# Token load of the next batch moved ahead of the last stack load in the SyncE queue

### What is the reference?

```python
xn = layernorm(x)                                     # x: 16 x 1024 x 256
q = einsum('bnhd,hed->bnhe', xn by heads, Wq)
attn = softmax(16**0.5 * einsum('bnhe,bmhe->bhnm', q, q))
s = (attn @ q) @ Wp.T + bp                            # 256 x 256
y = relu(xn @ W_fc.T)**2 @ W_proj.T                   # 256 -> 1024 -> 256
spikes = 5 steps: mem = 0.9*mem + y - (mem > 1); count of mem > 1
out = x + s * silu(spikes / 5)
```

### What does the change do?

Before, the stack of the fourth group was loaded at the end of a pass, and the next pass began with the token load. Now the pass begins with the token load of the next batch, and the fourth stack of the present batch comes behind it. In the first pass that stack is loaded ahead of the loop as before. The branch `exact` is a fallback that does not run on these inputs.

```diff
                 def body(b, parity, first, last):
                     if exact:
+                        if not first:
+                            load_stack(b, NG - 1)
                         place_max(b)
-                    elif last:
-                        load_checks()
                     if not last and not first:
                         load_x(b + 1)
+                    if not exact and not first:
+                        load_stack(b, NG - 1)
+                    if last and not exact:
+                        load_checks()
                     if not last and not exact:
                         turn_x(b + 1, 1 - parity)
                     if not first:
...
                     store_out(b, 0)
                     load_again(b, 1)
-                    load_stack(b + 1, NG - 1)
```

### What does the profiler show before the change?

The page is one execution under the profiler, slowest core; times in us unless marked ns, Lnnn a source line. Parts: engine busy times, 40 slices in busy tenths (PEclk is TensorE's granted clock), DMA queues, the critical chain, the costliest instruction groups (busy, mean ns, idle before and its releaser), DMA issues.

```text
span 2644.9 us, 68950 instructions
## 1 busy us (share of the span) xinstructions
PE 2419.8 (91%) x25920; PEld 1010.5 (38%) x25920; DVE 1623.3 (61%) x2444; ACT 1992.6 (75%) x2123; POOL 890.5 (34%) x801
## 2 busy tenths in 40 slices
PE   5999989989899898989989899997998979989997
PEld 2343434433344333433434344343443434434343
DVE  6457656566665566645666466754657656576574
ACT  4787868777787677877778677786877868768785
POOL 5324323243332334313343133432424323243330
PEclk8999999999999999999999999998999999999998
DMA  4112031220312203032120311203112031120300
GB/s 136 25 47 69 18 97 33 63 66 21 84 31 76 56 23 84 26 83 49 30 80 23 98 33 37 78 17 98 33 43 73 18 98 33 53 63 26 106 18 26
DMA packets 128474, 143.51 MB, mean 54 GB/s; under 512 B 81937, under 2 KB 84242, under 8 KB 125714
## 3 DMA queue, kind: packets, MB, share of 16 engines
q1 hardware_dynamic: 127858, 138.61, 19.3%
q10 hardware_dynamic: 288, 0.39, 0.1%
HBM read 89.11 MB, written 34.08 MB: 47 GB/s over the span
## 4 chain that ended last, share of the span: by engine, by line
PE 60%; SPq 15%; DVE 10%; DMA 8%; issue 6%; POOL 1%; ACT 0%; DVEq 0%; POOLq 0%; ACTq 0%
PE acc L717 26%; PE scores L744 13%; SPq L500 11%; PE aux L616 10%; PE aux L607 6%; DMA q_scratch<-q_lo 3%; PE aux L622 3%; DMA x_tok<-x 3%; DVE cnt L1045 2%; SPq L507 2%; DVE r L1028 2%; PE aux L691 1%; DMA out<-x_out 1%; DVE acc_t L1079 1%; DMA c_scratch<-c_row 1%
## 5 line engine op out<-in xcount | busy, mean ns | idle before, releaser
L921 ACT ACTIVATE e<-scores 128x1024 f32<-128x1024 f32 x2048 | 1950.5, 1026 | 598.9 <-PE scores L744 597.5
L717 PE MATMUL acc<-e,v_ones 128*32 128x512 f32 (+1 forms) x10240 | 1042.1, 525 | 16.7 <-DVE acc_t L1058 14.0
L744 PE MATMUL scores<-query_stack,key_stack 49*128 49x512 f16 x4096 | 728.8, 386 | 15.4 <-ACT e L921 7.1
L607 PE MATMUL aux<-xn_t,w_fc 64*128 64x512 f16 x3024 | 489.3, 383 | 148.9 <-DVE r L1028 117.4
L1311 POOL TENSOR_TENSOR r_squared<-r 128x512 f32<-128x512 f32 x256 | 300.9, 1175 | 829.7 <-DVE r L1028 806.3
L717 PEld LDWEIGHTS acc<-e,v_ones 128*32 128x32 f32 x10240 | 271.9, 110 | 495.4 <-issue 384.0
L616 PE MATMUL aux<-w_proj,h_t 64*128 64x256 f16 x6144 | 452.1, 269 | 5.7 <-POOL h_t L1314 2.4
L744 PEld LDWEIGHTS scores<-query_stack,key_stack 49*128 49x128 f16 x4096 | 168.8, 94 | 546.9 <-ACT e L921 391.1
L616 PEld LDWEIGHTS aux<-w_proj,h_t 64*128 64x128 f16 x6144 | 330.8, 94 | 114.0 <-PE aux L616 11.7
L1034 DVE TENSOR_TENSOR h_t<-r 128x512 f16<-128x512 f32 x256 | 341.6, 1335 | 33.8 <-ACT r L899 7.7
L1314 POOL TENSOR_TENSOR h_t<-r_squared,h_t 128x512 f16<-128x512 f32 x256 | 319.5, 1248 | 110.1 <-DVE h_t L1034 95.2
(11 more groups left out here) (78 smaller groups left out, 1047.5 us busy)
## 6 DMA issues: line engine op xcount, KB each, us to landing
key_stack<-q_scratch SPq DMA_DIRECT2D x381, 64.0 KB
query_stack<-q_scratch SPq DMA_DIRECT2D x381, 64.0 KB
x_tok<-x SPq DMA_DIRECT2D x16, 1024.0 KB, 4.8
x_out<-x SPq DMA_DIRECT2D x32, 512.0 KB, 4.1
out<-x_out SPq DMA_DIRECT2D x31, 512.0 KB, 2.7
q_scratch<-q_hi SPq DMA_DIRECT2D x32, 256.0 KB
q_scratch<-q_lo SPq DMA_DIRECT2D x32, 256.0 KB
query_stack<-c_scratch SPq DMA_DIRECT2D x128, 4.0 KB
```

What stands on the lines that cost most here:

```text
L607: return nc.tensor.matmul(bank[:, :], w_fc16[here, x, part, f * P:(f + 1) * P], xn_t16[parity][here, y, part, half * HALF:(half + 1) * HAL ...
L717: ins = nc.tensor.matmul(acc[STRIP * n:STRIP * (n + 1), cols], v_ones[:, j, G * g + n, :], e[:, tile, n % 2, cols], start=j == 0 and low = ...
L744: return nc.tensor.matmul(bank, key_stack[base:base + 49, at, j * P:(j + 1) * P], query_stack[base:base + 49, at, half * HALF:(half + 1) * ...
L921: nc.scalar.activation(e[:, tile % NE, :, :], scores[tile % 2][:, :, :], ACT.Exp, scale=4.0 if exact else SCORE_SCALE).then_inc(s.exp_done, 1)
```

### How fast was the old version?

| | |
|---|---|
| median of 3 runs | 2642.32 us (2638.37 to 2643.18) |
| the profiled execution: its time, its span | 2646.71 us, 2644.9 us |
| TensorE (PE) busy | 2419.8 us, 91% |
| ScalarE (ACT) busy | 1992.6 us, 75% |
| VectorE (DVE) busy | 1623.3 us, 61% |
| GpSimd (POOL) busy | 890.5 us, 34% |
| mean granted TensorE clock | 0.962 |
| token load `x_tok<-x`, 1024 KB, issue to landing | 4.8 us, median of 16 |
| residual load `x_out<-x`, 512 KB, issue to landing | 4.1 us, median of 32 |

### What happened to the run time?

New time over old: 0.984, so faster.

The changed kernel took 2598.12 us (median of 4 runs, 2596.14 to 2602.9) against 2640.35 us for the kernel before, run beside it: a ratio of 0.984, 95% interval 0.982 to 0.986. It is faster by 42 us (1.6%), not by the forecast 105 us, and the time lies outside the forecast range.

A forecast was written before the change was run, and what follows sets the result against it. TensorE sets the pace, stalled through VectorE's token wait in 14 batches. Per batch 5.8 us of wait plus 2.5 us of clock, less 0.8 us for VectorE, gives 7.5 us, 105 us in all: 2537 us, range 2505 to 2570 us.

The forecast's parts named there:

- The clock: TensorE after the token stall: a stall this short should not let it fall to half clock, giving about 2.5 us per batch.
- the saving on the wait: VectorE's wait for the token load, 9.0 us per batch: 5.8 us saved, about 3.2 us left.
- What bounds the kernel: TensorE, busy 91% of the span, waits 8.55 us for the relu behind VectorE's token wait, once per 14 middle batches.
- The earlier issue: SyncE's queue: the token load, ahead of the fourth group's stack, is issued at about 691.4 us, 7.3 us earlier.
- The cost of sharing: DMA engines: the token load, sharing with the residual load issued just before it, loses about 1.5 us per batch.
- VectorE as the next limit: VectorE, nearly full around the token wait, takes back about 0.8 us per batch as it becomes the next limit.

The follow-up runs named there:

- the stack held: The changed kernel with SyncE issuing the fourth stack only when the token load has landed, residual load still ahead: 2569.96 us, ratio to before 0.973.
- the tokens alone: The changed kernel with the residual load, then the fourth stack, issued only when the token load has landed: 2538.0 us, ratio to before 0.961.
- the residual behind: The changed kernel with the second half's residual load moved behind the fourth stack, which follows the token load at once: 2546.74 us, ratio 0.965.

### Why was the prediction right in direction and wrong in two terms?

The prediction said that TensorE stands still once per batch because VectorE waits for the next tokens, that the token load is late only because a stack load (queries and keys of the fourth head group, 0.79 MB) is ahead of it in SyncE's queue, and that issuing it 7.3 us earlier would save 105 us. Measured were 42 us. The cause of the outcome: **the earlier token load no longer has the DMA engines to itself. It lands 9.7 us after its issue instead of 4.8 us, so VectorE's wait falls only from 126.2 to 74.9 us.** The clock, which was to give back another 35 us, gave back nothing. When the sharing was mended, by issuing the residual load and the stack after the tokens had landed, the load took 4.9 us again, the wait fell to 14.2 us and the kernel took 2538.0 us, 99 us less than the kernel before beside it.

Per batch the forecast sum was 5.8 us of wait saved, 2.5 us from the clock and 0.8 us lost to VectorE, 7.5 us in all; measured were 51.3 / 14 = 3.7 us, -0.1 us and 0.2 us, 3.4 us in all. So two terms failed: the saving on the wait was forecast 2.1 us too high and the clock's share 2.6 us too high; VectorE took 0.6 us less than forecast.

- *What bounds the kernel: right.* The drop of the span by 47.5 us is TensorE's wait for the relu, 117.4 to 66.1 us, with 2.5 us more wait for the accumulator and 1.9 us more busy time against it.
- *The earlier issue: right.* Measured against the moment when VectorE is ready for the tokens, the issue moved 8.2 us in the batch around 690 us and 8.4 us on average over the 14; 7.3 us had been forecast.
- *The cost of sharing: the first term that failed.* The prediction allowed about 1.5 us for sharing the DMA engines with the residual load (512 KB of the input that is added at the end, issued just ahead). It was 9.7 - 4.8 = 4.9 us. With the residual load ahead and the stack held back, the load took 7.4 us, so the residual alone costs 2.5 us; with the stack behind and the residual away, 5.3 us, so the stack alone costs 0.4 us; both together cost 4.9 us, more than the two added. The stack was counted only for being late itself, as costing nothing; it was not late (TensorE's waits for stack loads were 4.6 us before and 4.5 us after), but it added 2.3 us to a token load that was already held up by the residual. The DMA packets in the traces show why the two do more together than apart. The token load is 128 packets of 8 KB, most of them 0.31 us long. Where the residual has landed before (the kernel before the change) or stands behind, none of them starts later than 5.0 us after the issue. With the residual ahead and the stack held, about 10 per load start later than 5.5 us, and they still take 0.31 us each. In the changed kernel again about 10 start that late, but packets of the stack now run beside them, and they take 0.72 us each. So the residual leaves a late rest, and the stack slows that rest; why the rest is left, and why it is slowed so much, is not shown.
- *The clock: the second term that failed, and not only as a consequence.* The prediction gave back 2.5 us per batch because a stall of the 3.2 us that it expected to be left should not let the clock fall. The stall left was 66.1 / 14 = 4.7 us, and TensorE's busy time did not fall at all (2419.8 to 2421.7 us). But with the stack held the stall was 35.5 / 14 = 2.5 us, shorter than the forecast one, and the busy time was 2418.3 us, still next to nothing gained. The traces show it directly: a stretch at granted clock 0.50 begins near each of the 14 token loads (5 us before the issue to 25 us behind it) both before and after the change, and near 13 of them with the stack held; TensorE's work in these stretches is 63, 60 and 49 us, and at the lower clock over the whole span 109, 115 and 106 us. With the tokens alone such a stretch begins near 4 of the loads (14 us of work), with the residual behind near 3 (10 us), and only there the busy time fell, by 21 us and, in the fastest execution, by 24 us. That is 1.5 to 1.7 us per batch, so the 2.5 us were too much even then.
- *VectorE as the next limit: right, and small here.* 0.8 us per batch were allowed. After the change it is 2.5 / 14 = 0.2 us; with the tokens alone (34.9 - 14.0) / 14 = 1.5 us.

So the forecast of 7.5 us per batch is about the price of the whole wait (107 / 14 = 7.6 us with the tokens alone), which the change took only in part. A reader who asks what the moved transfer will run beside could have come near the landing time from the page of before, by an estimate: 1.05 MB in 4.8 us is 218 GB/s, and at this rate the residual's 0.52 MB take 2.4 us more and the stack's 0.79 MB 3.6 us more, 10.8 us in all against 9.7 us measured. That this fits is in part luck: the same sum gives 8.4 us for the tokens and the stack without the residual, and that took 5.3 us.

The Trainium skill, "DMA: Bandwidth & Descriptors", section "Queues, rings and completion order", says that on each DMA engine "descriptors are consumed in ring order", but that a later one may finish its write before an earlier one. The residual load ahead delaying the tokens agrees with that (7.4 against 4.9 us). Taken alone, the order of the ring would leave a transfer behind without effect; with the residual moved away that is nearly so (5.3 us against 4.9 us for the tokens alone), with the residual ahead it is not (9.7 us against 7.4 us with the stack held), and the measurement decides.

### What carries over to other kernels?

A load moved ahead in a queue gains what it is issued earlier, less what it now shares: list which transfers are in flight at the new place, add up their bytes at the rate the profile shows, and take that as the bad case of the landing time, not the median of the old place. What is issued behind the load counts less than what is ahead of it: here the stack behind cost 0.4 us with nothing ahead, and 2.3 us with the residual ahead. Where one transfer ends a wait of the bottleneck, put it ahead of its neighbours and hold back those that are not urgent; here that was worth more (about 57 us) than the move itself (42 us). A gain by a recovered clock is not to be added to the sum on the ground that a stall becomes short: here 2.5 us of stall left per batch still gave none back.

### What was not expected of the hardware?

A load of 512 KB and twelve transfers of 64 KB beside the 1 MB load cost it 2.5 us and 0.4 us alone, but 4.9 us together: the late packets of 8 KB took 0.72 us each instead of 0.31 us while the stack's ran beside them. And the lower clock outlived a much shorter stall: with 4.7 us and with 2.5 us of stall per batch left TensorE's busy time was nearly unchanged (2421.7 and 2418.3 us, before 2419.8 us), with under 1 us left (10.3 us in 14 batches) it was 2398.8 us.
